# Attention kernel: plain keys copied one unit after the block-diagonal keys, preparation one unit earlier, outputs turned after the side work

### Which function is being tuned?

```python
x = x + _L0_xattn_ref(_layernorm(x, axis=-1), ctx_1024, ctx_1024, L0_xattn_Wq, L0_xattn_Wk, L0_xattn_Wv, L0_xattn_Wo)
x = x + _L0_ffn_ref(...)
x = x + _L1_xattn_ref(_layernorm(x, axis=-1), ctx_1024, ...)
x = x + _L1_ffn_ref(...)          # 16 experts, causal attention

# L0_xattn, 16 heads of 8 channels
q = (query @ Wq.T).reshape(B, T, H, D).transpose(0, 2, 1, 3)   # k and v alike, from ctx
att = jnp.einsum('bhqd,bhkd->bhqk', q, k) * scale
att = jax.nn.softmax(att, axis=-1)
y = jnp.einsum('bhqk,bhkd->bhqd', att, v)
return y.transpose(0, 2, 1, 3).reshape(B, T, C) @ Wo.T
```

### What was edited?

The plain key copy becomes a step of its own (move3), one unit behind the block-diagonal copies, and signals kt_sb; scores wait for k_sb, and all that reads KT or reuses the key bank waits for kt_sb. ScalarE's wait for the previous group's use of KT moves to move3. The steps of WHEN stand mostly one unit earlier (some at the same unit, a few turns two units earlier). On TensorE the side steps of a unit come before step_o, step_on and step_out. On GpSimd the power for the next group's norm stands before the last V move of the group.

```diff
--- before.py
+++ after.py
@@ -216,6 +216,7 @@
                 self.q_sb = sem(f"{layer}_q_sb")
                 self.k_ps = sem(f"{layer}_k_ps")
                 self.k_sb = sem(f"{layer}_k_sb")
+                self.kt_sb = sem(f"{layer}_kt_sb")
                 self.qd_in = [sem(f"{layer}_qd{n}_in") for n in range(2)]
                 self.s_ps = sem(f"{layer}_s_ps")
                 self.max_done = sem(f"{layer}_max_done")
@@ -384,7 +385,7 @@
 
 
 
-        def core(g, step_scores, step_mt, step_pv, step_o, step_on, step_out, step_add, side):
+        def core(g, step_scores, step_mt, step_pv, step_o, step_on, step_out, step_add, side, side_first=False):
             has_prev = not isinstance(g, int) or g > 0
             has_next = not isinstance(g, int) or g < GROUPS - 1
 
@@ -406,20 +407,23 @@
                     step_pv(*of(n - LAG))
 
                 phase, through = (n - LAG) % TILES, (n - LAG) // TILES * TILES - TILES
-                if of(through):
+                if of(through) and not side_first:
                     group, unit = of(through)
                     (step_o, step_on, step_out, step_add)[phase](group, unit // TILES)
                 for step, *which in side.get(n, ()):
                     step(*which)
-
-
-
-
-        WHEN = ({"stats": 0, "var": 0, "xh": 1, "xt": 3, "project": (3, 4, 5, 6), "lo": (3, 4, 5, 7),
-                 "turn": (7, 10, 14, 17), "move1": (7, 11, 14, 17), "move2": (8, 12, 15, 18)},
-                {"stats": 0, "var": 0, "xh": 1, "xt": 2, "project": (3, 4, 4, 5), "sum": (3, 4, 4, 5), "newton": 6,
-                 "scale_k": 6, "scale_q": 6, "rope1": 6, "rope2": 6, "hi": (6, 9, 10, 12), "lo": (6, 9, 11, 13), "rest1": 7,
-                 "rest2": 7, "turn": (8, 10, 13, 16), "move1": (8, 11, 14, 17), "move2": (8, 11, 14, 18)})
+                if of(through) and side_first:
+                    group, unit = of(through)
+                    (step_o, step_on, step_out, step_add)[phase](group, unit // TILES)
+
+
+
+
+        WHEN = ({"stats": 0, "var": 0, "xh": 1, "xt": 2, "project": (2, 3, 4, 5), "lo": (2, 3, 4, 5),
+                 "turn": (6, 10, 14, 17), "move1": (6, 10, 14, 17), "move2": (7, 11, 15, 18), "move3": (8, 12, 16, 18)},
+                {"stats": 0, "var": 0, "xh": 1, "xt": 2, "project": (2, 3, 3, 4), "sum": (3, 3, 4, 4), "newton": 5,
+                 "scale_k": 5, "scale_q": 5, "rope1": 5, "rope2": 5, "hi": (5, 8, 10, 12), "lo": (5, 9, 11, 13), "rest1": 6,
+                 "rest2": 7, "turn": (6, 10, 13, 16), "move1": (6, 10, 13, 16), "move2": (7, 11, 14, 17), "move3": (8, 12, 15, 17)})
 
         def side_steps(layer, g, prepare):
 
@@ -552,9 +556,11 @@
                 pool.wait_ge(L.var_ready, g + 1)
                 nc.gpsimd.tensor_tensor(rstd[:], vpe[:], mhalf[:, 0:GROUP], ALU.pow).then_inc(L.rstd_ready, 1)
 
-            def move_v(L, layer, g, first):
+            def move_v(L, layer, g, first, more):
 
                 for s in range(GROUP):
+                    if s == GROUP - 1 and more:
+                        token_rstd(L, g + 1)
                     pool.wait_ge(L.v_ready, GROUP * g + s + 1)
                     if not first:
                         pool.wait_ge(L.pv_done, UNITS * (g - 1) + TILES * (s + 1))
@@ -565,9 +571,7 @@
                         i = nc.gpsimd.tensor_tensor(V[:, s, :, 0:D], v, bqkv[:, 2 * C:3 * C].rearrange("p (h d) -> p h d", d=D), ALU.add)
                     i.then_inc(L.v_moved, 1)
 
-            def prepare(L, layer, g, first):
-                if not first:
-                    token_rstd(L, g)
+            def prepare(L, layer, g, first, more=True):
                 if layer == 1:
 
                     pool.wait_ge(L.xh_ready, GROUP * g + GROUP)
@@ -587,12 +591,13 @@
                         pool.wait_ge(L.kn_step, 2 * g + i + 1)
                         nc.gpsimd.tensor_tensor(k_out, k_out, knb[:].unsqueeze(1).unsqueeze(1).broadcast_to(heads), ALU.add)\
                             .then_inc(L.k_ready, 1)
-                move_v(L, layer, g, first)
+                move_v(L, layer, g, first, more)
 
             def attention(L, layer):
                 prepare(L, layer, 0, True)
-                with pool.Fori(1, GROUPS) as g:
+                with pool.Fori(1, GROUPS - 1) as g:
                     prepare(L, layer, g, False)
+                prepare(L, layer, GROUPS - 1, False, more=False)
 
             token_rstd(L0, 0)
             nc.gpsimd.memset(QD[:].rearrange("p s t j k -> p (s t j k)").bitcast(F32), 0.0).then_inc(zeros, 1)
@@ -652,7 +657,7 @@
             def attention(L, layer, more, done=(), early=False):
                 def k_moved(n):
 
-                    wait(pe, L.k_sb, n)
+                    wait(pe, L.kt_sb, n)
 
                 def wait_taken(n):
 
@@ -702,7 +707,7 @@
                         s, t = divmod(n, TILES)
                         if t == 0:
                             pe.wait_ge(L.q_sb, GROUP * g + s + 1)
-                            k_moved(GROUP * g + s + 1)
+                            pe.wait_ge(L.k_sb, GROUP * g + s + 1)
                         wait(pe, L.max_done, UNITS * g + n - len(S_BANK) + 1)
                         nc.tensor.matmul(bank[S_BANK[n % 2]][:], QT[:, s, t, :], KD[:, s % 2, t].rearrange("p j k -> p (j k)"),
                                          start=True, stop=True).then_inc(L.s_ps, 1)
@@ -713,6 +718,7 @@
                         wait(pe, L.exp_done, UNITS * g + n - len(ST_BANK) + 1)
                         if t == 0:
                             pe.wait_ge(L.mt_sb, GROUP * g + s + 1)
+                            pe.wait_ge(L.kt_sb, GROUP * g + s + 1)
                             pe.wait_ge(L.qd_in[s % 2], 64 * (GROUP // 2 * g + s // 2 + 1))
                         for j in range(4):
                             nc.tensor.matmul(dst[:, j * S:(j + 1) * S], sel[:, 4 * t + j, :], MT[:, s, :],
@@ -754,7 +760,8 @@
                         .then_inc(L.out_ps, 1)
 
                 def group(g, extra):
-                    core(g, step_scores, skip, step_pv, step_o, step_on, step_out, skip, with_more(side_steps(layer, g, prepare), extra))
+                    core(g, step_scores, skip, step_pv, step_o, step_on, step_out, skip,
+                         with_more(side_steps(layer, g, prepare), extra), side_first=True)
 
                 if early:
                     return prepare(0)
@@ -780,7 +787,7 @@
 
             def sim_sum(_):
 
-                pe.wait_ge(L0.k_sb, B)
+                pe.wait_ge(L0.kt_sb, B)
                 pe.wait_ge(prep, 10)
                 nc.tensor.matmul(bank[SIDE[1]][:, 0:E], ones[:], sim2[:], start=True, stop=True).then_inc(simsq_ps, 1)
 
@@ -900,7 +907,7 @@
 
                 def xt(_):
                     if isinstance(g, int) and g == 0:
-                        pe.wait_ge(L1.k_sb, B)
+                        pe.wait_ge(L1.kt_sb, B)
                     else:
                         pe.wait_ge(M.rwT_sb, g)
                     for s in range(GROUP):
@@ -975,16 +982,18 @@
                             act.wait_ge(zeros, 2)
                         act.wait_ge(L.k_ps, GROUP * g + s + 1)
                         wait(act, L.s_ps, UNITS * g + TILES * (s - 1))
-                        wait(act, L.st_ps, UNITS * (g - 1) + TILES * (s + 1))
                         nc.scalar.copy(*k_block(s, 0))
                         nc.scalar.copy(*k_block(s, 1))
 
                     def move2(s):
                         nc.scalar.copy(*k_block(s, 2))
-                        nc.scalar.copy(*k_block(s, 3))
-                        nc.scalar.copy(KT[:, s].rearrange("p t k -> p (t k)"), bank[SIDE[1]][:]).then_inc(L.k_sb, 1)
-
-                    steps = dict(xt=xt, project=project, move1=move1, move2=move2)
+                        nc.scalar.copy(*k_block(s, 3)).then_inc(L.k_sb, 1)
+
+                    def move3(s):
+                        wait(act, L.st_ps, UNITS * (g - 1) + TILES * (s + 1))
+                        nc.scalar.copy(KT[:, s].rearrange("p t k -> p (t k)"), bank[SIDE[1]][:]).then_inc(L.kt_sb, 1)
+
+                    steps = dict(xt=xt, project=project, move1=move1, move2=move2, move3=move3)
                     if layer == 1:
                         steps.update(newton=newton, hi=hi)
                     return steps
```

### What does the profiler show before the change?

One profiled execution on the slowest core, in us unless ns is written; L12 is line 12 of the kernel. 1 busy time (PEld: TensorE's weight loads), 2 busy tenths in 40 slices (PEclk: granted clock), 3 DMA queues, 4 the chain that ended last, 5 costly groups with the idle time before them and its releaser, 6 DMA issues.

```text
span 583.8 us, 10390 instructions
## 1 busy us (share of the span) xinstructions
PE 445.9 (76%) x3466; PEld 349.0 (60%) x3466; DVE 424.7 (73%) x1150; ACT 313.2 (54%) x725; POOL 144.4 (25%) x135
## 2 busy tenths in 40 slices
PE   1678887778667876594985886788677888999787
PEld 1445665556445755363664664565576777788676
DVE  7386665765885887878778778777478898884644
ACT  1477775866933213664664664775444716528230
POOL 5100100100522031333033023010262643534600
PEclk9789988998978989687797797899879999999898
DMA  7511101210100000111011010010000000000000
GB/s 202 175 38 38 37 19 46 42 41 18 37 19 1 2 10 10 37 24 31 19 38 37 19 37 18 18 37 20 1 1 0 1 1 20 1 1 19 2 14 23
DMA packets 24523, 16.80 MB, mean 29 GB/s; under 512 B 4129, under 2 KB 22177, under 8 KB 24353
## 3 DMA queue, kind: packets, MB, share of 16 engines
q1 hardware_dynamic: 24480, 16.26, 11.0%
HBM read 6.82 MB, written 1.05 MB: 13 GB/s over the span
## 4 chain that ended last, share of the span: by engine, by line
PE 34%; DVE 33%; issue 18%; ACT 9%; POOL 4%; DVEq 0%; POOLq 0%; ACTq 0%
PE bank L692 4%; PE bank L892 4%; DVE negm L1287 3%; DVE XH L1170 3%; PE bank L707 2%; PE bank L836 2%; PE bank L735 2%; PE bank L720 2%; DVE QK L1181 2%; DVE TH L1583 2%; PE bank L837 2%; PE bank L838 2%; PE bank L718 2%; DVE MT L1296 1%; DVE wide L1467 1%
## 5 line engine op out<-in xcount | busy, mean ns | idle before, releaser
L1287 DVE TENSOR_REDUCE negm<-bank 128x4 bf16<-128x512 f32 x128 | 86.9, 687 | 31.3 <-PE bank L707 30.1
L997 ACT ACTIVATE P<-bank 128x512 f32<-128x512 f32 x128 | 76.5, 601 | 44.6 <-PE bank L720 44.4
L707 PE MATMUL bank<-KD,QT 128*128 128x512 f32 x128 | 69.3, 547 | 27.9 <-DVE QT L1197 11.4
L720 PE MATMUL bank<-QD,KT 128*128 128x512 f32 x128 | 64.9, 507 | 0.0
L692 PE MATMUL bank<-ident,QK 128*128 128x128 f32 x256 | 45.1, 335 | 15.5 <-ACT KT L985 5.4
L718 PE MATMUL bank<-MT,sel 128*128 128x128 bf16 x512 | 54.2, 232 | 0.0
L836 PE MATMUL bank<-wqkv_hi,QK 128*128 128x384 f32 x128 | 49.1, 383 | 3.3 <-DVE wide L1465 2.9
L692 PEld LDWEIGHTS bank<-ident,QK 128*128 128x128 f32 x256 | 38.2, 176 | 19.8 <-issue 13.3
L707 PEld LDWEIGHTS bank<-KD,QT 128*128 128x128 f32 x128 | 27.8, 221 | 35.9 <-issue 17.2
L718 PEld LDWEIGHTS bank<-MT,sel 128*128 128x128 bf16 x512 | 31.9, 104 | 23.4 <-issue 18.5
L837 PE MATMUL bank<-wqkv_lo,QK 128*128 128x384 f32 x128 | 45.4, 355 | 0.0
(11 more groups left out here) (197 smaller groups left out, 1058.7 us busy)
## 6 DMA issues: line engine op xcount, KB each, us to landing
QD<-QT SPq DMA_DIRECT2D x128, 64.0 KB, 2.0
CT<-ctx_dram SPq DMA_DIRECT2D x8, 256.0 KB, 3.2
wide<-wqkv_dram SPq DMA_DIRECT2D x1, 1536.0 KB, 6.5
X<-x_dram SPq DMA_DIRECT2D x4, 256.0 KB, 5.2
out_dram<-X SPq DMA_DIRECT2D x4, 256.0 KB, 2.0
wmo<-wmo_dram SPq DMA_DIRECT2D x1, 512.0 KB, 6.9
wkv<-wkv_dram SPq DMA_DIRECT2D x2, 128.0 KB, 3.4
HT<-wg_dram SPq DMA_DIRECT2D x1, 192.0 KB, 5.4
```

The costliest lines, as they stand in the source:

```text
L707: nc.tensor.matmul(bank[S_BANK[n % 2]][:], QT[:, s, t, :], KD[:, s % 2, t].rearrange("p j k -> p (j k)"), start=True, stop=True).then_inc( ...
L720: nc.tensor.matmul(dst[:], KT[:, s, t, :], QD[:, s % 2, t].rearrange("p j q -> p (j q)"), start=False, stop=True, skip_group_check=True).t ...
L997: nc.scalar.activation(P[:, n % PRING, :], bank[ST_BANK[n % 2]][:], ACT.Exp, scale=SCORE_SCALE)\
L1287: V_.tensor_reduce(negm[:, s, 4 * t:4 * t + 4], bank[S_BANK[n % 2]][:].rearrange("p (j k) -> p j k", j=4), AX, ALU.max, negate=True).then_ ...
```

### What were the times without the change?

| | us |
|---|---|
| median of 3 runs | 583.61 (581.51 to 585.3) |
| the profiled execution | 585.62, its span 583.8 |
| busy over the span: PE | 445.9 (76%) |
| DVE (VectorE) | 424.7 (73%) |
| ACT (ScalarE) | 313.2 (54%) |
| POOL (GpSimd) | 144.4 (25%) |
| granted TensorE clock, mean | 0.904 of full speed |

### What did the forecast say?

No engine is full; hand-overs between in-order engines pace each group of 16 units. A bit over a fifth of some 50 us of waits was taken as gained, 4 us plus 7, 11 in all: 583.6 to 573 us, range 562 to 586.

### Did it help?

The kernel now needs 0.88% more time.

The changed kernel takes 588.26 us (median of 9 runs, 586.22 to 589.32), against 583.61 us before: 1.0088 times as long, with a 95% interval of 1.0059 to 1.0117. It is slower, by 0.9%. The profiled run's span is 586.7 us.

What follows compares the result with a forecast made beforehand.

Steps and rivals of the forecast that it cites:

- TensorE's waits for the plain key copy: First attention: PE waited 6.7 us in 85 for a copy the score matmul does not read; scores would start without it.
- for ON, the normalized outputs: First attention: PE waited 3.9 us in 85 before a transpose; with the key copy 10.6 us, standing for about 18.
- a gain of 4 us: First attention's share of the forecast: 4 us of the 11 in all, part of a bit over a fifth taken as gained.
- the turns forward by a unit: First attention: the change brings turns and copies forward by a unit; no size of its own.
- the step that failed: Second attention: three TensorE waits, 16.1 us in two groups or 32 in four, all loosened; 7 us taken as gained.
- TensorE's order: Side work put ahead of PE's ON transpose, counted among what loosens the first attention's waits; no size of its own.
- The strongest way to no gain: Earlier, closer projections and splits stall DVE and ScalarE ahead of score maxima and exponentials: 589 us; no chance of its own.
- the first attention's wait for VR: DVE waited 9.2 us in 85 of the first attention; doubling it, 16 us over four groups, would outweigh the gain.

### Why was the prediction wrong?

The prediction was 573 us (562 to 586), faster; measured were 588.3 us, against 583.6 before. The main cause is the second attention's earlier list of units, together with TensorE's new order, in which the preparation of the next group (side work) comes before the outputs. With that list put back as before, and the split copies, the new order and the whole first attention kept, the kernel took 572.9 us, 15.3 us less than with the change, and the second attention 178.7 us instead of 193.6. With only the order put back in the second attention it took 185.1 us:

| second attention, us | outputs first | side work first |
|---|---|---|
| list as before | 179.1 | 178.7 |
| early list | 185.1 | 193.6 |

So the early list costs 6.0 us with the old order and 14.9 with the new one. (In the kernel with both old, the first attention has its old list and order too.)

**First attention, point by point.** The prediction took TensorE's waits for the plain key copy (6.7 us in 85) and for ON, the normalized outputs (3.9), as loosened and forecast a gain of 4 us. The waits did go, the scores' wait for the keys wholly and that for ON to 0.5 us, and the term was too small: the stretch from the second group's norm fell from 134.3 to 127.1 us, and the time before it by another 1.6. With the key copies split and the power moved, and nothing else, the stretch took 130.8 us, 3.5 of the 7.2; all of that stood in one group, in which the granted clock was 0.91 before and 1.00 with the split, so the trace does not tell the split from the clock. The prediction also had the turns forward by a unit; only the first of the four turns moved.

**Second attention: the step that failed.** The prediction named three waits of TensorE in two groups: 8.9 us for OT (the turned outputs, which ScalarE copies behind its blocked split), 5.3 for QT (the turned queries) and 1.9 for the plain keys. "The earlier preparation and the split one unit further ahead of OT loosen all three", it said, and forecast 7 us less; it got 11.4 more. The waits for OT and QT went from the list, that for the keys grew to 2.4, and the time went to other waits. That for OT was a wait for the preparation under another name. With the key copies split, the old list and the outputs first, TensorE waited 8.7 us for OT in two groups; with the old list and side work first it waited 8.1 us at the turn instead, and with the early list 10.7. Waits in two groups with the old list and side work first, 244 to 330.1 us:

```profile
PE bank L697 <- DVE QK L1190: 8.1, 4, 3.7
PE bank L712 <- DVE QT L1206: 4.6, 2, 2.3
...
PE bank L655 <- DVE SM L1179: 1.5, 1, 1.5
```

The earlier units did not make the preparation ready earlier. Timeline of the changed kernel, from the norm of a group to its first turn (start, us, engine, line; other work left out):

```profile
295.23 1.25 DVE L1179 TENSOR_SCALAR SM<-X,mean,rstd 128x128 f32 x4 [0.32 <-POOL rstd L557]
...
297.61 0.79 PE L684 MATMUL bank<-wq,ATT 128*128 128x128 f32 x2 [0.75 <-ACT ATT L956]
298.19 1.06 PE L685 MATMUL bank<-wkv,CT 128*128 128x256 f32 x2
299.05 1.06 PE L750 MATMUL bank<-ident,OS 128*128 128x128 f32 x4
299.76 0.78 PE L712 MATMUL bank<-KD,QT 128*128 128x512 f32 x1
...
300.14 0.26 DVE L1312 RECIPROCAL osum<-bank 128x16 f32<-128x16 f32 x1 [2.18 <-PE bank L750]
...
304.43 0.48 PE L712 MATMUL bank<-KD,QT 128*128 128x512 f32 x1
...
305.27 0.45 PE L684 MATMUL bank<-wq,ATT 128*128 128x128 f32 x2
...
306.14 0.48 PE L712 MATMUL bank<-KD,QT 128*128 128x512 f32 x1
...
307.65 0.50 PE L712 MATMUL bank<-KD,QT 128*128 128x512 f32 x1
...
313.12 0.76 DVE L1190 TENSOR_TENSOR QK<-wide,QK 128x256 fp32r<-128x256 f32 x2 [0.78 <-ACT QK L949]
...
313.94 1.97 PE L697 MATMUL bank<-ident,QK 128*128 128x128 f32 x8 [5.26 <-DVE QK L1190]
```

The same stretch with the second attention's list as before, side work first:

```profile
286.14 1.11 DVE L1179 TENSOR_SCALAR SM<-X,mean,rstd 128x128 f32 x4
...
287.89 0.48 PE L712 MATMUL bank<-KD,QT 128*128 128x512 f32 x1
...
290.21 0.48 PE L684 MATMUL bank<-wq,ATT 128*128 128x128 f32 x2 [0.75 <-ACT ATT L956]
...
291.00 0.47 PE L712 MATMUL bank<-KD,QT 128*128 128x512 f32 x1
...
293.29 0.47 PE L712 MATMUL bank<-KD,QT 128*128 128x512 f32 x1
...
294.80 0.49 PE L684 MATMUL bank<-wq,ATT 128*128 128x128 f32 x2
...
295.37 0.58 PE L712 MATMUL bank<-KD,QT 128*128 128x512 f32 x1
...
296.71 0.47 PE L712 MATMUL bank<-KD,QT 128*128 128x512 f32 x1
...
300.03 0.50 PE L712 MATMUL bank<-KD,QT 128*128 128x512 f32 x1
...
304.79 1.97 PE L697 MATMUL bank<-ident,QK 128*128 128x128 f32 x8 [3.73 <-DVE QK L1190]
```

From the norm to the first turn it is 18.71 us with the early list (295.23 to 313.94) and 18.65 with the old one (286.14 to 304.79). The other two groups agree: 17.5 and 18.7 us, and 17.4 and 18.6. The first projection (L684) starts 2.4 us after the norm with the early list and 4.1 with the old one, but the fourth 10.0 and 8.7: the head start is gone before the sums, Newton step, rotation and split. In the time to the turn TensorE did four score matmuls (L712) with the early list and six with the old one, as its instructions stand in one order and the turn comes at unit 6 or 8. With less to do meanwhile it waited 5.3 to 5.5 us before the first turn of a group instead of 3.7, some 5 us in three groups. The chain's length is no constant: to the first turn it was 16.8 to 17.6 us with the early list and the outputs first, and 20.1 to 21.9 with the projections alone early.

That is a part of the 14.9 us between the two lists. Over the whole attention TensorE's waits grew by 6.2 us at the turns, 7.6 for the maxima and 4.8 for the norm, and those for QT (10.7) and most of that for ON (5.1 to 0.7) went; in all it idled 6.5 us more and was busy 8.5 us longer. And 4.2 of the 14.9 us fall before the second group's norm (49.9 and 45.7 us). There the first turn comes 26.2 us after the norm with both lists, and putting the projections back changed nothing (49.9); putting the turn, the rest of the preparation and the moves back gave all of it.

The Trainium skill, page "PSUM — Partial Sum Buffer", section "Engine vs sequencer instructions", says that the queues of the other engines are strictly first in, first out and that matmuls start and complete in program order. The trace agrees: TensorE idles 5.26 us at the turn, and the output transposes listed behind it come after it.

**No single step of the list carries it.** With the first turn (and its moves) alone put back to unit 8 the kernel got slower, 591.0 us, and the second attention took 197.5. VectorE's head block (Newton step to split), from 312.69 to 317.63 us of that trace, then stood before the output that TensorE needs next, and TensorE waited 4.99 us for it. From there, the head chain put back gave 5.3 us of the second attention, the moves from PSUM 3.9, and both 11.4. Early projections alone cost 7.4 us against the old list, and putting back only them gave 0.4, which is nothing in single traces. These effects don't add; that one part's wait hides another's would fit, and is not shown by itself.

**TensorE's order**, the side work ahead of the outputs, was taken as a gain. In the second attention it costs 8.5 us with the early list and nothing with the old one. In the timeline of the changed kernel the output transposes (L750) stand behind the first projection, which itself waits for its input, and VectorE waits 2.18 us for them before it takes up that projection. In the old list the first projection is a unit later, behind these transposes.

**The strongest way to no gain**, projections and splits packed closer so that VectorE and ScalarE stall, was priced at 589 us, and the time came within 1 us of it. That is partly luck. Early projections and the early head chain are parts of the loss, but the price was worked out by doubling the first attention's wait for VR, and that wait fell from 9.2 to 6.0 us in 85. The loss is in the second attention, and 8.5 us of it hang on TensorE's order, which that way did not name.

**A rival, the lower clock.** In the second attention PE was busy 141.2 us with the change and 132.7 with the old list, for the same matmuls. With the projections alone put back PE was busy only 136.8 us and the attention took 193.2, against 193.6: TensorE idled 7.2 us before a group's first turn instead of 5.3 to 5.5. So 4.4 us of faster matmuls only lengthened waits. How much of the other 4.1 us lies on the path stays open.

The clock also goes with the time within one and the same program. In 19 runs beside the first set of experiments the kernel before took from 580.05 us, at a mean granted clock of 0.917, to 588.21 us, at 0.889; that is some 3 us for each 0.01 of clock, an estimate from these runs. The changed kernel's nine runs had 0.881 to 0.889, and took 586.22 us at 0.889. So its 0.9% against the kernel before may go wholly through the clock. The four runs with the old list had 0.898 to 0.910: by the same estimate some 6 of the 15.3 us between them and the change go with the clock, and some 9 do not. Whether the stalls lower the clock or a lower clock makes the stalls is not shown. Open too is how the first attention's gain divides between split, list and order.

### What carries over to other kernels?

Listing a step earlier on engines that work in order helps only if it is then ready earlier. Measure the chain from its first step to the one that blocks. If that length stays (18.71 and 18.65 us here), an earlier unit only leaves less work to be done while the chain runs. Where a list and an order change together, run all four combinations: here the order cost 8.5 us with one list and nothing with the other. Judge each stage by its own start and end: here one attention gained 7 us and the other lost 11, and the total showed 0.9%. Look first how far a stage with unchanged code scatters (192.2 to 195.5 us here), and compare the granted clocks of the runs. A copy with a semaphore of its own, so that a consumer waits only for what it reads, brought 4.0 us by the medians (582.3 to 578.3), together with the power moved on GpSimd; the two were not tried apart.

### What did the runs show of the hardware?

TensorE's granted clock fell after short waits, not only after long pauses. In the changed kernel PE waited 1.87 us for the norm at 295.75 us and 0.75 us for its copy at 297.61. The score matmul at 299.76 took 0.78 us, and those from 304.43 on 0.48; these would fit the two levels of 1.2 and 2.4 GHz if some 0.18 us of the matmul did not depend on the clock, an estimate from the two times. With the old list the same matmul after the norm, at 287.89, took 0.48. Over the group the granted clock was 0.82 with the change and 0.88 with the old list. One program's runs differed by 8 us with the clock: 580.05 us at 0.917 and 588.21 us at 0.889 for the kernel before.

The Trainium skill, page "TensorE: Matmul & The Clock Gate", section "What's actually happening", says that the clock is set by how busy TensorE has been recently; the trace agrees in that the slow matmuls stand behind waits.
